# Expert products in plain fp32, four expert buffers and a second DRAM accumulator

**Profile.** One profiled execution on the slowest core, in us unless ns is written; L12 is line 12 of the kernel. 1 busy time (PEld: TensorE's weight loads), 2 busy tenths in 40 slices (PEclk: granted clock), 3 DMA queues, 4 the chain that ended last, 5 costly groups with the idle time before them and its releaser, 6 DMA issues. The chain is left out here.

```text
span 5422.3 us, 63777 instructions
## 1 busy us (share of the span) xinstructions
PE 4228.4 (78%) x19489; PEld 2564.7 (47%) x19489; DVE 3207.4 (59%) x7520; ACT 2089.9 (39%) x4560; POOL 2243.3 (41%) x1833
## 2 busy tenths in 40 slices
PE   5878778787787659999996877878778787747666
PEld 2444434444344348888885434444344443423222
DVE  6475574655747346666664545555455554549788
ACT  2332324324243235555553525445254452521111
POOL 1433334343243446666664425334153351523343
PEclk8988999899998879999998999989999899978777
DMA  2000000000000058887876212212112121130100
GB/s 78 9 27 17 26 27 8 27 13 30 27 8 27 9 157 231 231 230 224 228 227 168 70 52 50 70 28 78 54 49 71 28 77 54 40 130 14 55 37 19
DMA packets 247636, 406.86 MB, mean 75 GB/s; under 512 B 49755, under 2 KB 115483, under 8 KB 247427
## 3 DMA queue, kind: packets, MB, share of 16 engines
q1 hardware_dynamic: 209538, 332.95, 19.8%
q0 software_dynamic: 37888, 71.49, 5.9%
HBM read 255.13 MB, written 82.07 MB: 62 GB/s over the span
## 5 line engine op out<-in xcount | busy, mean ns | idle before, releaser
L1529 POOL TENSOR_TENSOR l_probs<-l_probs,l_rsum 128x1024 f32<-128x1024 f32 x256 | 484.5, 1895 | 366.6 <-DVE l_rsum L1482 364.6
L919 PE MATMUL moe_bank<-moe_rowsT_part,moe_gu_part 128*128 128x256 f32 x4608 | 572.3, 285 | 12.9 <-DVE moe_rowsT_part L1028 7.7
L919 PEld LDWEIGHTS moe_bank<-moe_rowsT_part,moe_gu_part 128*128 128x128 f32 x4608 | 562.5, 193 | 31.1 <-issue 29.8
L472 POOL TENSOR_TENSOR l_probs<-l_probs,l_rsum 128x256 f32<-128x256 f32 (+3 forms) x256 | 318.8, 1255 | 296.1 <-DVE l_rsum L427 296.1
L381 PE MATMUL l_bank<-l_kpad,l_qT 128*128 128x128 f32 (+3 forms) x1024 | 330.8, 453 | 139.1 <-PEq L742 139.1
L1475 DVE TENSOR_REDUCE l_nmax<-l_psum 128x2 f32<-128x1024 f32 x256 | 313.1, 1223 | 177.7 <-PE l_psum L1435 175.3
L1504 ACT ACTIVATE l_probs<-l_psum,l_nmax 128x512 f32<-128x512 f32 x512 | 347.7, 685 | 164.9 <-DVE l_nmax L1475 162.8
L447 ACT ACTIVATE l_probs<-l_probs,l_nmax 128x384 f32<-128x384 f32 (+3 forms) x512 | 282.8, 553 | 294.8 <-DVE l_nmax L420 294.8
L420 DVE CUSTOM_DVE_ANT_0 l_probs<-l_bank,l_bias 128x384 f32<-128x384 f32 (+3 forms) x512 | 230.8, 488 | 221.9 <-PE l_bank L381 221.7
L919 PE MATMUL moe_bank<-moe_dn_part,moe_hid_part 128*128 128x512 f32 x1152 | 283.6, 400 | 67.4 <-POOL moe_hid_part L1106 59.7
L1464 PE MATMUL l_psum<-cst_ident,l_probs 128*128 128x128 f32 x2048 | 296.8, 282 | 49.6 <-ACT l_pT L1514 41.6
(11 more groups left out here) (256 smaller groups left out, 8590.4 us busy)
## 6 DMA issues: line engine op xcount, KB each, us to landing
moe_w_gu<-in_w_gate SPq DMA_DIRECT2D x64, 768.0 KB, 10.6
moe_w_gu<-in_w_up SPq DMA_DIRECT2D x64, 768.0 KB, 12.3
moe_w_dn<-in_w_down SPq DMA_DIRECT2D x64, 768.0 KB, 6.7
l_q_stack<-l_q_high SPq DMA_DIRECT2D x256, 64.0 KB, 2.0
l_k_stack<-l_k_high SPq DMA_DIRECT2D x256, 64.0 KB, 2.0
l_k_stack<-l_k_low SPq DMA_DIRECT2D x256, 64.0 KB, 2.0
l_q_stack<-l_q_low SPq DMA_DIRECT2D x256, 64.0 KB, 2.0
scratch_rows<-l_x2w SPq DMA_DIRECT2D x8, 1152.0 KB, 4.7
```

What stands on the lines that cost most here:

```text
L472: pool.tensor_tensor(pr, pr, rsum[:, n % 4, :].rearrange("p (h a) -> p h a", a=1) .to_broadcast([P, 2, width(t)]), ALU.mult).then_inc(prob ...
L919: mm = pe.matmul(out, left(a).bitcast(F32R), right(b).bitcast(F32R), start=(first and k == 0), stop=(last and k == len(TERMS) - 1))
L1529: pool.tensor_tensor(pr, pr, rsum[:, n % DEEP, :].rearrange("p (h a) -> p h a", a=1) .to_broadcast([P, 2, S]), ALU.mult).then_inc(probs_re ...
```

**Timings so far.**

| what | value |
|---|---|
| time, median of 3 runs (lowest to highest) | 5398.35 us (5391.53 to 5403.63) |
| the profiled execution's span | 5422.3 us |
| TensorE matmul busy, share of the span | 4228.4 us, 78% |
| VectorE, ScalarE, GpSimd busy | 3207.4, 2089.9, 2243.3 us |
| expert stage: first and last first-layer matmul start | 1960.1 and 2926.2 us |
| 2300 to 2600 us: TensorE busy, granted clock, DMA share | 275.88 of 300 us, 0.99, 0.79 |
| load of a batch's `acc` rows, issue to landing | median 6.6 us, 8 loads |

**Computes.**

```python
xb = x_buf[:E * C].reshape(E, C, -1)            # E = 64, C = 256, 512 channels
g = jnp.einsum('ecd,edf->ecf', xb, w_gate)      # f: 384
u = jnp.einsum('ecd,edf->ecf', xb, w_up)
h = jax.nn.silu(g) * u
y = jnp.einsum('ecf,efd->ecd', h, w_down).reshape(E * C, -1)
safe = jnp.where(valid, idx, 0)
contrib = y[safe] * (flat_w * valid.astype(flat_w.dtype))[:, None]
routed = jax.ops.segment_sum(contrib, tok, num_segments=T)
...
out = routed + shared
...
x = _layernorm(x + out)      # the second layer begins with this norm
```

**Modification.** The experts' products become one plain fp32 matmul each, and the splits and their tiles go. Weights, rows, indices and outputs get four buffers. A second DRAM accumulator `acc1` is set to zero at the program's start; odd experts add into it, and an expert's adds wait for those of the expert two before. At each batch of the second layer, GpSimd issues a DMA that adds the rows of `acc1` to the loaded rows of `acc` in SBUF, and VectorE's norm waits for it.

```diff
                     sp.dma_start(scr["rows"][T + j * P:T + (j + 1) * P, :], x2w[:, 0, :]).then_inc(setup_slots, 16)
                     sp.dma_start(scr["acc"][T + j * P:T + (j + 1) * P, :], x2w[:, 0, 0:D]).then_inc(setup_slots, 16)
+                for a in ACC_NAMES[1:]:
+                    sp.dma_start(scr[a].rearrange("(t p) n -> p t n", p=P),
+                                 x2w[:, 0:1, 0:D].to_broadcast([P, NT * B + NJ, D])).then_inc(zeroed, 16)
                 sp.wait_ge(setup_slots, (2 + 2 * NJ) * 16)
...
                     if first:
                         sp.wait_ge(late_in, len(LATE) * 16)
+                        sp.wait_ge(zeroed, 16)
                     sp.wait_ge(tail_in, 48)
...
+DEPTH = 4
+ACCS = 2
+ACC_NAMES = ("acc", "acc1")
...
-        NI = E // 2
+        ROUNDS = E // DEPTH
         lists = sb("lists", [P, P])
         listsT = sb("listsT", [P, E * NJ])
-        w_gu = [sb(f"w_gu{s}", [P, NC, 2 * F]) for s in range(2)]
-        w_dn = [sb(f"w_dn{s}", [P, NF, D]) for s in range(2)]
-
-        gu_parts = [[sb(f"gu_part{s}{part}", [P, NC, 2 * F]) for part in range(2)] for s in range(2)]
-        dn_parts = [[sb(f"dn_part{s}{part}", [P, NF, D]) for part in range(2)] for s in range(2)]
-        rowsT_parts = [[sb(f"rowsT_part{s}{part}", [P, NC, CAP]) for part in range(2)] for s in range(2)]
-        hid_parts = [[sb(f"hid_part{s}{part}", [P, NF, CAP]) for part in range(2)] for s in range(2)]
-        rows = [sb(f"rows{s}", [P, NJ, XW]) for s in range(2)]
+        w_gu = [sb(f"w_gu{s}", [P, NC, 2 * F]) for s in range(DEPTH)]
+        w_dn = [sb(f"w_dn{s}", [P, NF, D]) for s in range(DEPTH)]
+        rows = [sb(f"rows{s}", [P, NJ, XW]) for s in range(DEPTH)]
+        rowsT = [sb(f"rowsT{s}", [P, NC, CAP]) for s in range(2)]
         hid = [sb(f"hid{s}", [P, NF, CAP]) for s in range(2)]
-        y = [sb(f"y{s}", [P, NJ, D]) for s in range(2)]
-        gidx = [sb(f"gidx{s}", [P, NJ], I32) for s in range(2)]
-        sidx = [sb(f"sidx{s}", [P, NJ], I32) for s in range(2)]
-        wcur = [sb(f"wcur{s}", [P, NJ]) for s in range(2)]
+        y = [sb(f"y{s}", [P, NJ, D]) for s in range(DEPTH)]
+        gidx = [sb(f"gidx{s}", [P, NJ], I32) for s in range(DEPTH)]
+        sidx = [sb(f"sidx{s}", [P, NJ], I32) for s in range(DEPTH)]
+        wcur = [sb(f"wcur{s}", [P, NJ]) for s in range(DEPTH)]
...
                     if not first:
-                        sp.wait_ge(gu_low, e * 2 - 2)
+                        sp.wait_ge(gu_full, e * NF - (DEPTH - 1) * NF)
                     sp.dma_start(w_gu[s][:, :, 0:F], A["w_gate"][e].rearrange("(c p) n -> p c n", p=P)).then_inc(gu_in[s], 16)
                     sp.dma_start(w_gu[s][:, :, F:2 * F], A["w_up"][e].rearrange("(c p) n -> p c n", p=P)).then_inc(gu_in[s], 16)
                     if not first:
-                        sp.wait_ge(dn_low, e - 1)
+                        sp.wait_ge(dn_full, e * NJ - (DEPTH - 1) * NJ)
                     sp.dma_start(w_dn[s][:, :, :], A["w_down"][e].rearrange("(c p) n -> p c n", p=P)).then_inc(dn_in[s], 16)
-                over_pairs(sp, step)
+                over_experts(sp, step)
...
-                TERMS = ((0, 0), (0, 1), (1, 0))
-
-                def product(out, left, right, first, last):
-
-                    for k, (a, b) in enumerate(TERMS):
-                        mm = pe.matmul(out, left(a).bitcast(F32R), right(b).bitcast(F32R),
-                                       start=(first and k == 0), stop=(last and k == len(TERMS) - 1))
-                    return mm
-
...
-                def down(e, s, start=False):
-                    pe.wait_ge(dn_low, e + 1)
-                    pe.wait_ge(hid_low, e * NF + NF)
+                def down(e, s, i, start=False):
+                    pe.wait_ge(dn_in[s], i * 16 + 16)
+                    pe.wait_ge(hid_done, e * NF + NF)
                     for j in range(NJ):
                         if not start:
                             pe.wait_ge(y_done, e * NJ - NJ + j + 1)
                         for f in range(NF):
-                            mm = product(bank[5 + j][:, :], lambda a: hid_parts[s][a][:, f, j * P:(j + 1) * P],
-                                         lambda b: dn_parts[s][b][:, f, :], f == 0, f == NF - 1)
+                            mm = pe.matmul(bank[5 + j][:, :], hid[s % 2][:, f, j * P:(j + 1) * P], w_dn[s][:, f, :],
+                                           start=(f == 0), stop=(f == NF - 1))
                         mm.then_inc(dn_full, 1)
 
                 def step(e, s, i, first, last):
-                    pe.wait_ge(gu_low, e * 2 + 2)
-                    pe.wait_ge(t_low, e * NJ + NJ)
+                    pe.wait_ge(gu_in[s], i * 32 + 32)
+                    pe.wait_ge(t_out, e * NJ + NJ)
                     for f in range(NF):
                         if not (first and s == 0):
                             pe.wait_ge(hid_done, e * NF - NF + f + 1)
                         for half in range(2):
                             at = half * F + f * P
                             for c in range(NC):
-                                mm = product(bank[2 + f][:, half * CAP:(half + 1) * CAP],
-                                             lambda a: gu_parts[s][a][:, c, at:at + P],
-                                             lambda b: rowsT_parts[s][b][:, c, :], c == 0, c == NC - 1)
+                                mm = pe.matmul(bank[2 + f][:, half * CAP:(half + 1) * CAP], w_gu[s][:, c, at:at + P],
+                                               rowsT[s % 2][:, c, :], start=(c == 0), stop=(c == NC - 1))
...
-                        act.activation(rowsT_parts[s][0][:, :, j * P:(j + 1) * P].bitcast(F32R),
-                                       bank[j][:, :].rearrange("p (c q) -> p c q", q=P), ACT.Copy).then_inc(t_high, 1)
+                        act.activation(rowsT[s % 2][:, :, j * P:(j + 1) * P], bank[j][:, :].rearrange("p (c q) -> p c q", q=P),
+                                       ACT.Copy).then_inc(t_out, 1)
...
                         if not first:
-                            act.wait_ge(added, e * 32 - 32)
+
+                            act.wait_ge(added[s % ACCS], (e - s % ACCS) * (32 // ACCS) - 32 * (DEPTH // ACCS - 1))
                         act.activation(y[s][:, j, :], bank[5 + j][:, :], ACT.Copy, scale=wcur[s][:, j:j + 1])\
                             .then_inc(y_done, 1)
...
-                def split_gu(s, i, k):
-
-                    act.wait_ge(gu_in[s], i * 32 + 32)
-                    act.activation(halves(gu_parts[s][0], k).bitcast(F32R), halves(w_gu[s], k), ACT.Copy)\
-                        .then_inc(gu_high, 1)
...
-                        if not first:
-                            act.wait_ge(hid_low, e * NF - NF)
-                        act.activation(hid[s][:, f, :], bank[2 + f][:, 0:CAP], ACT.Tanh, scale=0.5).then_inc(tanh_done, 1)
-                        if f < 2 and not (last and s == 1):
-                            split_gu(1 - s, i + s, f)
-                    act.wait_ge(dn_in[s], i * 16 + 16)
-                    if not first:
-                        act.wait_ge(dn_full, e * NJ - NJ)
-                    act.activation(dn_parts[s][0][:, :, :].bitcast(F32R), w_dn[s][:, :, :], ACT.Copy).then_inc(dn_high, 1)
-                    for f in range(NF):
-                        act.wait_ge(hid_done, e * NF + f + 1)
-                        act.activation(hid_parts[s][0][:, f, :].bitcast(F32R), hid[s][:, f, :], ACT.Copy)\
-                            .then_inc(hid_high, 1)
-                    if not (last and s == 1):
-                        turn(e + 1, 1 - s, first and s == 0)
+                        if not (first and s < 2):
...
-                def low(part, whole):
-
-                    high, rest = part
-                    return dve.tensor_tensor(rest.bitcast(F32R), whole, high, ALU.subtract)
-
-                def split_gu(e, s, k):
-                    dve.wait_ge(gu_high, e * 2 + k + 1)
-                    low([halves(part, k) for part in gu_parts[s]], halves(w_gu[s], k)).then_inc(gu_low, 1)
-
-                def turn(e, s):
-
-                    for j in range(NJ):
-                        dve.wait_ge(t_high, e * NJ + j + 1)
-                        low([part[:, :, j * P:(j + 1) * P] for part in rowsT_parts[s]],
-                            bank[j][:, :].rearrange("p (c q) -> p c q", q=P)).then_inc(t_low, 1)
-
-                def take_weights(e, s, first):
...
-                        if f < 2 and not (last and s == 1):
-                            split_gu(e + 1, 1 - s, f)
                     scatter_list(e, s, first)
                     if not last:
-                        dve.wait_ge(gathered[s], i * 32 + 32)
-                        gather_list(e + 2, s)
-                    if not (last and s == 1):
-                        turn(e + 1, 1 - s)
-                    dve.wait_ge(dn_high, e + 1)
```

(160 more changed lines are left out.)

12 lines of the change are left out of this document (5 added, 7 removed).

**Outcome.** The edit cost 2.6% of the run time.

The kernel got slower: 5538.82 us (median of 4 runs, 5532.66 to 5548.23) against 5400.69 us before (median of 4), a ratio of 1.0258 (95% interval 1.0243 to 1.0273), or +139 us. The page of the changed kernel has these lines; the three groups are the first and second layer of the experts and the first stage's projection.

What follows compares the result with a forecast made beforehand. The prediction took TensorE to be the limit where the change acts. It summed 5398 + 130 (experts) - 5 (stage's start and end) + 35 (zeroing) + 15 (merge) to about 5573 us, between 5510 and 5640 us.

Steps and rivals of the forecast that it cites:

- TensorE is the limit: Expert stage: TensorE bounds it; of all removed splits, only the 1.08 us wait for split hidden values lies on the path.
- An expert goes from 14.9 to 17.0 us: Expert stage: two longer records per product instead of three, some 2.1 us more per expert, +130 us over 64 experts.
- The stage's start and end lose 5 us: Start and end of the expert stage: their splits go, -5 us.
- Zeroing ahead of the first input: Program start: writing 8.9 MB on SyncE's queue ahead of the first batch's input takes 36 us, counted as exposed; 35 summed.
- The merge costs 15 us: Second layer's batches: the accumulating load behind the plain load shows fully in the first, mostly covered in others, +15 us.
- The deeper buffers and the halved chain of adds: Expert stage: these free nothing that TensorE waits for; no term in the sum.
- The way to a faster kernel: Expert products: records of 380 and 190 ns, 14.7 us per expert, zeroing and merge hidden, about 5385 us; 6% for faster.

**Why the prediction was right in its direction and range, and too high.**

**Main cause.** The experts were and are limited by TensorE, and in plain fp32 the same products occupy it longer: 1016.0 instead of 855.9 us of busy time, 16.38 instead of 15.2 us for each expert. With the plain products alone the kernel took 5460.2 us against 5395.5 us, +65 us. The rest is the second accumulator, which must be cleared and merged; added alone to the old split products it took 5463.4 us, +68 us. Together that is 133 of the measured 139 us. The prediction, 5573 us with a range of 5510 to 5640, had both and was 34 us too high. Its terms were off by more than that: the experts by +55 us and the clearing by some +17 us, against some -32 us for the merge and -15 us for the buffers. That the total came so near is in part luck.

**TensorE is the limit, and of the removed splits only a wait of 1.08 us per expert lies on its path.** Right. In mid-stage TensorE was busy 275.88 of 300 us and is now busy for all of them at the full granted clock, while VectorE dropped to a quarter of its work without any gain.

**An expert goes from 14.9 to 17.0 us, +130 us.** The direction was right and this was the largest mis-sized term: it is 15.2 to 16.38 us, and +75 us over the stage's first-layer records (966.1 to 1040.7 us). The new period is at the low end of the prediction's bounds of 213 to 235 and 427 to 446 ns, of which its rows show only the last: 48 records (one matmul instruction each in the trace) start 216 ns apart (10.36 us to the transposes), the transposes take 0.87 us, and 12 records start 429 ns apart (5.15 us to the next expert). The prediction took the middle, up to the 446 ns that it had from the first stage's projection, by busy time. The old period was read too short from a single expert, whose two first layers start 15.05 us apart and not 14.9; the mean over the stage is 15.2 us (966.1 us from the first to the last first-layer record, less some 8.8 us for the last expert's own records, over 63 steps). At the full clock, which is the 2.4 GHz level, 2 x 429 ns for 512 columns is four cycles per column. The Trainium skill, FP8 and Floating Point Precision, section TensorE Precision Notes, says that true FP32 makes four passes through the array; the trace agrees.

**The stage's start and end lose 5 us.** Nearly right: 1.7 and 6.1 us, 7.8 us together, so that the stage as a whole takes 67 us more.

**Zeroing ahead of the first input costs 36 us (35 in the sum), all exposed.** The mechanism was right and the size wrong. The writes take 32.4 us from issue to landing, but they run beside the loads that stand before them: at 376 to 410 GB/s from 10 to 40 us of the changed kernel, where the rate taken from a row was 245 GB/s. The first product came at 42.9 instead of 23.0 us, 20 us later, and the expert stage began 18 us later (a figure with much scatter: in the kernel before and in two others with the same first stage the experts begin at 1945.0, 1939.2 and 1928.7 us, and in the two with the zeroing ahead at 1963.4 and 1958.6 us). With the zeroing issued behind the first input the first product was back at 23.1 us, and the kernel's loss fell from 139 to 127 us, with an uncertainty nearly as large as that gain. The Trainium skill, DMA: Bandwidth & Descriptors, section Queues, rings and completion order, says that each DMA engine consumes a ring's descriptors in order; the return to 23.1 us agrees.

**The merge costs 15 us, mostly covered after the first batch.** This is the step that failed. In the first batch it showed in full: from the load's issue to the norm 16.9 instead of 6.0 us, 10.9 us more. In the seven others it was not covered: the accumulating load takes 9.3 us from issue to landing and starts only when the plain load has landed, VectorE takes the new batch's norm before the old batch's tail (its output projection, its own norm and what follows), and so TensorE waited 5.59 to 10.18 us for the tail's norm instead of 3.85 us. From the first to the last batch's opening norm in the second layer such waits were 56.3 us in all, and 51.0 us with the second accumulator alone, where each of the three kernels without a merge had 36.0 us. The merge alone, as the difference of two kernels that both have plain products and four buffers, is 47 us, give or take some 14 us. The 10.9 us and the longer waits make up some 30 us of it; the rest isn't assigned. In some batches the products behind the wait also ran at a lower granted clock (5.89 us for eight instead of 3.70 us in the second).

**The deeper buffers and the halved chain of adds free nothing that TensorE waits for.** Right for the plain products: with two buffers and one accumulator, with four and one, and with four and two, the stage takes 1040.8, 1040.6 and 1040.7 us. With the old split products the halved chain did save 8.7 us, since TensorE had waits there. Four buffers with one accumulator took 15 us more than two buffers with one (5475.3 against 5460.2 us), which the prediction put at nothing. The expert stage has no part in it, and no run shows its cause: in the profiled executions a wait at the second layer's batch starts is 12 us longer with four buffers, but the same wait varies by more than that between kernels with the same code there (49.6 and 68.3 us).

**The way to a faster kernel**, records of 380 and 190 ns at a higher clock, did not occur: at full clock they start 429 and 216 ns apart.

**What to carry to other kernels.**

Where TensorE is already busy for 92% of a stage, count its passes before anything else: taking work off three other engines bought back only the 8% of waits, and the plain products cost more than that. Two buffers or a chain that nothing on the critical engine waits for can be doubled without gain, while what a second accumulator needs (clearing and merging) lands where another engine waits for it. A wait added to an engine's in-order queue is covered only if nothing urgent stands behind it in that queue.

**What the runs showed of the hardware that was not expected.**

- The DMA engines moved up to 410 GB/s over 10 us while zeros were written to DRAM beside the loads; in the kernel before, the same first 40 us show 165 to 264 GB/s in stretches of 10 us.
- A longer wait of TensorE went with a lower clock behind it in some batches only: the stretch with the 8.48 us wait had a granted clock of 0.66 where the kernel before had 0.91, and eight equal products took 5.89 us instead of 3.70 us. Behind a wait of 10.18 us in the next batch they took 3.70 us, and in the kernel before they once took 6.11 us behind a wait of 3.85 us.
- The three kernels without a merge, whose second-layer code is the same, wait 49.6, 61.6 and 68.3 us in all before the output projections of seven batches. With two buffers and plain products all seven are at most 7.1 us; in the kernel before one is 6.8 us and the longest of the other six 10.5 us. The queues of instruction transfers moved 1.77, 2.18 and 2.43 MB in these three. That these transfers set the wait is suggested by this and not shown.
